# Both batches in one block: the first and third stage, the norms and the head of the fourth stage of a four-stage kernel

## The edit

The loops over batches in the first stage, the third stage and the head of the fourth are gone; `norm` takes several parts and does each of its steps for all of them in one block. In the first stage, GpSimd makes the first layer's two rotary tables. In the third, the tiles of both batches form one stream of 16, in turn; the scores use 32 rows of TensorE for each head group, with one masked query tile for all groups, and the banks of output and state are doubled.

```diff
-        def norm(tokens=None, features=None, rms=False, eps=1e-5, dst=None, scale=None, bias=None,
-                 residual=None):
+        def norm(*parts, rms=False, eps=1e-5):
...
+                    for k, part in enumerate(parts):
+                        for h in range(NH):
+                            statistics(k, part, range(4 * h, 4 * h + 4))
+                    for k, part in enumerate(parts):
+                        for h in range(NH):
+                            normalise(k, part, range(4 * h, 4 * h + 4))
...
+        def first_table(dst, src, k):
+            return nc.gpsimd.tensor_tensor(dst[:, :, :], src[:, :, :],
+                                           QKS[:, k, :].unsqueeze(1).to_broadcast([P, NT, 256]), ALU.mult)
...
# first stage
-            with nc.Fori(0, B) as b:
-                norm(tokens=x_tiles(b), dst=XS[:, :])
-                norm(features=XS, rms=True, eps=1e-6, dst=XN[:, :], scale=PA[:, 0:1])
+            norm(*[Part(tokens=x_tiles(b), dst=XSa[b][:, :]) for b in range(B)])
+            norm(*[Part(features=XSa[b], dst=XNa[b], scale=PA[:, 0:1]) for b in range(B)], rms=True, eps=1e-6)
...
+                    operands(0, 0)
+                    operands(0, 1)
+                    scan(0)
+                    operands(1, 0)
+                    residual(0)
+                    operands(1, 1)
+                    scan(1)
+                    residual(1)
...
+                @block.gpsimd
+                def _(pool):
+                    pool.wait_ge(tables_loaded, 3 * 16)
+                    first_table(COSL, COS0, 0)
...
+                    for i in range(UNITS):
+                        unit(i)
+                        if i % 3 == 1 and i > 3:
+                            output(i // 3 - 1)
+                    output(UNITS // 3 - 1)
...
# before the second stage
                 @block.sync
                 def _(sp):
-                    src = a["qks"][0:1, :, :].partition_broadcast(P)
-                    sp.dma_start(QKS[:, :, :], src.rearrange("p o k n -> p (o k) n")).then_inc(qks_dma.sem, 16)
-                    sp.wait_ge(qks_dma.sem, qks_dma.take(16))
...
-                    for k in range(2):
-                        make_table(nc.vector, 0, k)
+                    sp.wait_ge(wq_loaded, 16)
...
# after the second stage
-            with nc.Fori(0, B) as b:
-                with nc.Block() as block:
-                    @block.scalar
-                    def _(act):
-                        nc.scalar.activation(YT[:, :], XT[:, :, :].rearrange("p b s -> p (b s)")
-                                             [:, bass.ds(b * S, S)], ACT.Copy)
-                norm(features=YT, residual=x_batch(b))
+            norm(*[Part(features=XT[:, b, :], residual=x_batch(b)) for b in range(B)])
...
# third stage
-                    nc.vector.memset(QM, 0.0)
...
+                    def scores(i):
+                        t, b = i // B, i % B
+                        pe.wait_ge(qm_in.sem, qm_in.take())
+                        for pair in range(2):
+                            if i > 0:
+                                pe.wait_ge(a_in.sem, a_in.take())
+                            for g in (2 * pair, 2 * pair + 1):
+                                rows = slice(32 * g, 32 * g + 32)
+                                mm = nc.tensor.matmul(
+                                    PS[:, g, :].rearrange("p (j s) -> p j s", j=4),
+                                    KEk[b][rows, t * P:(t + 1) * P], QM[rows, i % 2, :, :],
+                                    start=True, stop=True, tile_position=(32 * g, 0))
+                            mm.then_inc(a_ps.sem, 1)
...
+                    for i in range(TILES):
+                        scores(i)
+                        if i < TILES - B:
+                            state(i)
+                        elif i < TILES:
+                            pe.wait_ge(bd_in.sem, bd_in.take())
+                        if i > 0:
+                            outputs(i - 1)
...
-                            for g in range(3):
-                                rows = slice(32 * g, 32 * g + 32)
-                                for j in range(4):
-                                    q = nc.scalar.activation(QM[rows, t % 2, g, j, :],
-                                                             QP[rows, t * P:(t + 1) * P], ACT.Copy,
-                                                             scale=HM[rows, j:j + 1])
+                        for j in range(4):
+                            q = nc.scalar.activation(QM[:, i % 2, j, :], QPk[b][:, t * P:(t + 1) * P], ACT.Copy,
+                                                     scale=HM[:, j:j + 1])
...
# head of the fourth stage
-            with nc.Fori(0, B) as b:
-                norm(tokens=x_tiles(b), dst=XN[:, :])
+            norm(*[Part(tokens=x_tiles(b), dst=XNk[b]) for b in range(B)])
```

More of the change, by code:

```diff
@@ L201, in _ @@
                 def _(pe):
[L202 to L213, removed]
+                    for k, part in enumerate(parts):
+                        if part.features is not None:
+                            for t in range(NT):
+                                tr = nc.tensor.transpose(bank_tiles(4 * k, t),
+                                                         part.features[:, t * P:(t + 1) * P], ident[:, :])
+                                if t % 4 == 3:
+                                    tr.then_inc(to_tokens.sem, 1)
+                    for k, part in enumerate(parts):
+                        if part.dst is not None:
+                            for t in range(NT):
+                                pe.wait_ge(ntok_in.sem, ntok_in.take())
+                                tr = nc.tensor.transpose(bank_tiles(4 * k + 2, t), NTOKk[k][:, t, :],
+                                                         ident[:, :])
+                                if t % 4 == 3:
+                                    tr.then_inc(nfeat_in.sem, 1)
                     ntok_in.settle(pe)
@@ L252, in _ @@
[L252 to L258, removed]
+                                nc.vector.tensor_scalar(NTOKk[k][:, t, :], part.source(k, t),
+                                                        rstdk[k][:, t:t + 1], None, ALU.mult)\
+                                    .then_inc(done.sem, 1)
+                            else:
+                                nc.vector.tensor_scalar(NTOKk[k][:, t, :], part.source(k, t),
+                                                        mvk[k][:, t, 0:1], rstdk[k][:, t:t + 1],
+                                                        ALU.subtract, ALU.mult).then_inc(done.sem, 1)
@@ new lines, in _ @@
+                    for k, part in enumerate(parts):
+                        for h in range(NH):
+                            statistics(k, part, range(4 * h, 4 * h + 4))
+                    for k, part in enumerate(parts):
+                        for h in range(NH):
+                            normalise(k, part, range(4 * h, 4 * h + 4))
+                    for k, part in enumerate(parts):
+                        if part.residual is not None:
+                            dve.wait_ge(res_in.sem, res_in.take(NT))
+                            nc.vector.tensor_tensor(part.residual, part.residual, NTOKk[k][:, :, :], ALU.add)
@@ L263, in _ @@
                 def _(pool):
[L264 to L268, removed]
+                    for k in range(len(parts)):
+                        for h in range(NH):
+                            cols = slice(4 * h, 4 * h + 4)
+                            pool.wait_ge(var_in.sem, var_in.take())
+                            nc.gpsimd.tensor_tensor(rstdk[k][:, cols], vek[k][:, cols], minus_half[:, 0:4],
+                                                    ALU.pow).then_inc(rstd_in.sem, 1)
                     var_in.settle(pool)
@@ L272, in _ @@
                 def _(act):
[L273 to L279, removed]
+                    for k, part in enumerate(parts):
+                        if part.dst is not None:
+                            for h in range(NH):
+                                act.wait_ge(nfeat_in.sem, nfeat_in.take())
+                                nc.scalar.activation(part.dst[:, h * HALF:(h + 1) * HALF],
+                                                     PS[:, 4 * k + 2 + h, :], ACT.Copy, scale=part.scale)
                     nfeat_in.settle(act)
@@ new lines, in mixed_layers_kernel, with _, operands, scan @@
+            norm(*[Part(tokens=x_tiles(b), dst=XSa[b][:, :]) for b in range(B)])
+            norm(*[Part(features=XSa[b], dst=XNa[b], scale=PA[:, 0:1]) for b in range(B)], rms=True, eps=1e-6)
+            with nc.Block() as block:
+                @block.tensor
+                def _(pe):
+                    for i in range(6 * B):
+                        b, h, k = i // 6, i // 3 % 2, i % 3
+                        if i >= 8:
+                            pe.wait_ge(gates_act.sem, i - 7)
```

(231 more changed lines are left out.)

451 lines of the change are left out of this document (167 added, 284 removed).

## The computation

```python
x = x + _layernorm(_L0_attn_ref(_layernorm(x)))   # first stage: gates, linear scan, gated feed-forward
x = x + _layernorm(_L0_ffn_ref(_layernorm(x)))    # second: 6 layers of local attention (16 heads, window 32) and feed-forward
x = x + _layernorm(_L1_attn_ref(_layernorm(x)))   # third: causal linear attention, 16 heads of 8
x = x + _layernorm(_L1_ffn_ref(_layernorm(x)))    # fourth: 8 experts, each takes its top 128 tokens of a batch

# first stage
x_scan = sigmoid(g) * tanh(v);  a = 0.001 + 0.998 * sigmoid(d)     # g, v, d = rmsnorm(x) @ W
x = x + linear_scan(x_scan, a)
x = x + silu(yn @ W_gate) * (yn @ W_up) @ W_out                    # yn = rmsnorm(x)

# third stage
q = softmax(q, axis=-1) * Hs ** (-0.5)
k_exp = exp(k - max(k, axis=2))
kv = cumsum(outer(k_exp, v), axis=2) / (cumsum(k_exp, axis=2) + 1e-09)
xo = einsum('bhtc,bhtcd->bhtd', q, kv)
```

## Where the time went without the edit

| | us |
|---|---|
| time, median of 3 | 2248.99 |
| profiled execution, its own time | 2254.9 |
| its span in the trace | 2253.1 |
| PE busy | 1972.8 (88%) |
| DVE busy | 1755.9 (78%) |
| ACT busy | 1446.8 (64%) |
| POOL busy | 1241.5 (55%) |

### One profiled run, no edit

One profiled execution on the slowest core, in us unless ns is written; L12 is line 12 of the kernel. 1 busy time (PEld: TensorE's weight loads), 2 busy tenths in 40 slices (PEclk: granted clock), 3 DMA queues, 4 the chain that ended last, 5 costly groups with the idle time before them and its releaser, 6 DMA issues. The chain is left out here.

```text
span 2253.1 us, 80350 instructions
## 1 busy us (share of the span) xinstructions
PE 1972.8 (88%) x33532; PEld 1478.1 (66%) x33532; DVE 1755.9 (78%) x3964; ACT 1446.8 (64%) x5172; POOL 1241.5 (55%) x869
## 2 busy tenths in 40 slices
PE   5549999999999999999999999999999946582577
PEld 2228868688686877868778686886868623241355
DVE  4569969799796987969789697997969657666644
ACT  2219959688695977959689596886959616250122
POOL 1118858578584886848768486784848411120000
PEclk8669999999999999999999999999999967785799
DMA  2001112121120211202122120211101000001000
GB/s 102 0 29 41 42 34 56 30 72 40 36 62 22 75 35 47 56 23 75 28 57 56 32 63 20 63 53 39 55 20 42 25 12 1 0 0 57 0 0 19
DMA packets 88153, 85.54 MB, mean 38 GB/s; under 512 B 15360, under 2 KB 82944, under 8 KB 87168
## 3 DMA queue, kind: packets, MB, share of 16 engines
q1 hardware_dynamic: 87808, 80.62, 12.6%
HBM read 25.51 MB, written 1.05 MB: 12 GB/s over the span
## 5 line engine op out<-in xcount | busy, mean ns | idle before, releaser
L999 POOL TENSOR_TENSOR RN<-N,minus_half 128x8 f32<-128x8 f32 x384 | 632.8, 1648 | 174.0 <-DVE N L927 174.0
L838 ACT ACTIVATE PB<-PS,NMX 128x64 f32<-128x64 f32 x1536 | 469.1, 333 | 30.0 <-DVE NMX L947 29.9
L597 PE MATMUL PS<-WQ,XS 128*128 128x256 f32 x1536 | 435.3, 406 | 14.6 <-SPq L541 12.9
L838 ACT ACTIVATION_READ_ACCUMULATOR PB<-PS,NMX 128x1 f32 x1536 | 343.9, 224 | 0.0
L597 PEld LDWEIGHTS PS<-WQ,XS 128*128 128x128 f32 x1536 | 261.8, 190 | 51.7 <-SPq L541 13.2
L994 POOL TENSOR_TENSOR RR<-R 128x512 f32<-128x512 f32 x192 | 244.8, 1275 | 78.6 <-DVE QK L957 78.6
L821 ACT ACTIVATE QKT<-PS 128x512 f32<-128x512 f32 x384 | 229.0, 596 | 89.0 <-PE PS L683 88.9
L994 POOL TENSOR_TENSOR RR<-R1B,R2B 128x512 f32<-128x512 f32 x192 | 244.6, 1274 | 70.8 <-DVE QK L957 70.8
L267 POOL TENSOR_TENSOR rstd<-ve,minus_half 128x4 f32<-128x4 f32 x40 | 40.5, 1012 | 403.3 <-DVE ve L237 349.4
L957 DVE SCALAR_TENSOR_TENSOR QK<-RN,RR 128x512 f32<-128x512 f32 x384 | 261.7, 682 | 0.6 <-POOL RR L994 0.6
L927 DVE TENSOR_REDUCE N<-SQ 128x8 f32<-128x512 f32 x384 | 259.9, 677 | 0.0
(11 more groups left out here) (212 smaller groups left out, 3665.1 us busy)
## 6 DMA issues: line engine op xcount, KB each, us to landing
VS<-XB SPq DMA_DIRECT2D x384, 96.0 KB, 2.1
VS<-XB SPq DMA_DIRECT2D x288, 32.0 KB, 2.0
WQ<-in_wqkv SPq DMA_DIRECT2D x40, 192.0 KB, 2.7
WO<-in_wo SPq DMA_DIRECT2D x6, 512.0 KB, 4.1
XS<-XT SPq DMA_DIRECT2D x10, 256.0 KB, 3.2
XS<-XT SPq DMA_DIRECT2D x10, 255.8 KB, 3.9
BIG<-in_wgu SPq DMA_DIRECT2D x1, 2048.0 KB, 8.4
W<-in_w SPq DMA_DIRECT2D x6, 341.0 KB, 3.2
```

Of the source, the lines that this page charges most:

```text
L597: mm = nc.tensor.matmul(PQ[:, m % 2, j * 256:(j + 1) * 256], XSb[b][:, t0:t0 + P], WQ[:, pair * 384:pair * 384 + 256], start=True, stop=True)
L838: ex = nc.scalar.activation(PB[:, g % 2, u, :], SC[:, h, DH * t:DH * t + DH], ACT.Exp, bias=NMX[:, u:u + 1], accum_out=PSUMS[:, g % 2, u:u ...
L999: nc.gpsimd.tensor_tensor(RN[:, g % 2, :], N2[:, g % 2, :], minus_half[:, :], ALU.pow)
```

## On the chip

Run time went down by 4.0%.

The changed kernel takes 2160.5 us (median of 4 runs, 2157.21 to 2162.26), the kernel before in the same comparison 2251.05 us: a ratio of 0.9596 with a 95% interval of 0.9577 to 0.9615, or 90.6 us less.

The account below looks back on a forecast made before the run. It saw the gain where VectorE and TensorE wait for each other, with TensorE setting the third stage's tile period. Terms 26 + 9 + 7 + 7 + 9 + 12 + 17 = 87 us, less 3, gave 2165 us (2145 to 2188).

Parts of the forecast that it names:

- First stage: First stage: two batches in one block fill VectorE's handover gaps, saving 26 us of 126.
- The feed-forward: First stage's feed-forward: two batches in one block fill gaps, about 5 us of the stage's 26.
- Between first and second stage: Before the second stage: scales' wait and two table products on VectorE go to an earlier load and GpSimd, 9 us.
- From the second to the third stage: After the second stage: the norm loses a copy and a gap, and a 3.5 us memset goes; 7 us.
- head of the fourth stage: Head of the fourth stage: twice 12.9 us becomes 19, saving 7 us.
- Third stage, norms and preparation: Third stage ahead of the tiles: norms and preparation save 9 us over both batches.
- Start and tail of the tile loop: Third stage: some 8 us of start and 5.90 of tail paid once instead of twice, 12 us.
- Tile loop: Third stage: 32-row scores run two at once, period falls from 5.08 to 4.0 us, 16 tiles save 17 us.
- blocks that collide: Whole kernel: denser blocks collide, taking 3 us off the summed saving of 87 us.
- The feared half clock: Third stage: no row-group overlap and TensorE at half clock, 10.8 us a tile, kernel about 2272; chance of slower 0.02.

## Review

### Why the prediction was right, and where a step of it failed

The prediction was 2165 us (2145 to 2188); measured were 2160.5 us. The main cause of the 90.6 us is that both batches' work now stands in the same blocks, so that each engine has the other batch's work while it would wait, and starts and tails of blocks are paid once. The second cause is the scores of the third stage on 32 rows of TensorE for each head group. Used alone in the kernel before, with the smaller query tile that they allow and without its memset, they brought 30.0 us (2251.7 to 2221.7 us). The other 60.6 us need the rest of the change; 9.2 of them lie ahead of the second stage, where the tables on GpSimd and an earlier load act, which leaves about 51 us for merging. With the 128-row score matmuls put back and all else changed, the smaller query tile too, the kernel took 2185.1 us: the geometry itself is worth 24.6 us. That merging removes waits is read from the two traces, not from a run that splits it: VectorE's idle time in the changed stretches fell from 148.5 to 87.4 us, and 12.8 of these 61.1 us lie in the tile loops with their tails, where the 32-row form acts as well.

Point by point, in the spans of the traces:

- First stage, 26 us forecast, 21.4 measured. The first norm gave 3.7 us (forecast 3), the second norm with gates and scan 11.3 (forecast 11), the third norm 4.7 (forecast 6), the last 1.7 (forecast 1). The feed-forward gave 0.1 us where 5 were forecast: two blocks of 17.1 and 16.8 us became one of 33.8 us. This step failed. It took VectorE's gaps in the block for slack, while TensorE was busy 16.07 of 17.1 us before and 31.42 of 33.8 us after, at a granted clock of 0.94 and 0.98. The rows (columns: stretch and its length, busy time of PE, PEld, DVE, ACT and POOL with the number of instructions, granted clock, DMA share, GB/s), the kernel before first:

```profile
49.10:66.20 17.10, 16.07 (x40) 7.17 (x39) 9.65 (x14) 2.98 (x5) 0.00 (x0) 0.94 0.00 0
...
67.00:100.80 33.80, 31.42 (x76) 13.83 (x75) 19.34 (x29) 6.57 (x11) 1.80 (x1) 0.98 0.00 0
```

With VectorE's four additions and the waits ahead of them left out, the block still took 33.2 us. So VectorE's additions do not set its length. In the changed kernel's block TensorE's rows of two records each start 0.86 us apart, one behind the other, which is 0.43 us for a record at full clock: the matmuls set the length, and merging cannot shorten them.
- Between first and second stage, 9 us forecast for the two tables on GpSimd and the earlier load of the scales, 9.2 measured. GpSimd makes the tables inside the gates' and feed-forward's blocks, and VectorE's busy time between the stages fell from 15.2 to 10.5 us, half of the gain; the rest is wait.
- From the second to the third stage, 7 us forecast, 6.3 measured; head of the fourth stage, 7 forecast, 5.6 measured.
- Third stage, norms and preparation: 9 us forecast, 11.6 measured, of which 7.7 are the norm up to the first reduction (20.2 us for two batches before, 12.5 after) and 3.9 the preparation. Here VectorE was busy nearly all the time, so little could be gained.
- Start and tail of the tile loop once instead of twice: 12 us forecast, 16.0 measured (start 16.0 to 4.5 us, tail 11.8 to 7.3 us). For the start the reason given was the wrong one. With the 32-row form alone and the batches still in a loop, each start was already down from 8.0 to 3.7 us, as the query tile is made by 4 copies on ScalarE instead of 12 and a product on VectorE. So 8.5 of the start's 11.5 us come from the smaller query tile, and only 3.0 from paying it once.
- Tile loop: 17 us forecast, 20.8 measured. The mechanism was right, and sizes in it were off: the period was put at 4.0 us, and it is 3.34. VectorE's terms had been added up to 3.9 us as if each waited for the one ahead, but they start one behind the other: two masks of 1.23 us each take 2.34 us together. TensorE's need had been put at 3.7 us, with scores that run two at a time, inferred from a cheap row of the second stage's 64-row matmuls; with the 32-row form alone a whole tile on TensorE took 2.9 us (1890.24 to 1893.15 us), with all four head groups of the scores at once in 1.07 us where the full form takes 3.44. In the changed kernel the scores take 1.69 us, because their second pair waits for a mask of VectorE, which sets the period. That the overlap is what shortens the tile is shown: 5.09 us a tile with 128 rows, 3.34 with 32. The Trainium skill's page "TensorE: Matmul & The Clock Gate", in its section "Why this matters for your kernels", says that matmuls in distinct row groups run concurrently and that a matmul of 32 rows alone takes as long as one of 128. The trace agrees: one record of the scores is 0.64 us long on average in the 32-row form and 0.62 in the full form, so it is the overlap that differs. The 20.8 us are less than 16 times the fall of the steady period (27.8 us), since the first two tiles of the changed kernel took 9.56 us, and the tiles at both ends of a batch were shorter than 5.08 us before; the mean tile went from 4.72 to 3.42 us.
- 3 us had been taken off for blocks that collide. Nothing of the kind shows: the second stage took 1655.14 and 1655.00 us. The last norm of the third stage, not in the sum, gave 1.8 us.

The errors went both ways, 5 us too much for the feed-forward and 4 each too little for the start with tail and for the tiles, and so the sum came out closer than its terms; that part is luck.

The feared half clock in the new tile loop came for its first two tiles only. The granted clock was 0.50 (the level of 1.2 GHz) over the first 9.7 us of tiles, with TensorE busy for 9.02 of them, and 0.99 over the next 40 us, with TensorE busy throughout. The first two tiles took 9.56 us where two later ones take 6.68.

### What to carry to other kernels

Before merging two loops into one stream, look for each block at which engine is full, not at the one that you watch for gaps: merging took idle time out of norms, scans and set-up (48 us of VectorE's, outside the tile loops, with what the earlier load and the smaller query tile gave) and nothing out of a block in which TensorE was already busy 94% of the time. Where a matmul's operand is mostly zeros by head, give each group of 32 rows its own matmul; with nothing merged this took the tile from 5.08 to 3.25 us, and it made the operand cheaper to build, which cut the start of each loop from 8.0 to 3.7 us. Once one engine runs without gaps, the order of independent tiles in the stream is free: all of one batch and then all of the other cost the same as in turn.

### What the hardware showed that was not expected

The addition of two SBUF tiles on VectorE that updates the state takes 0.29 us in some tiles and up to 1.07 in others. GpSimd's product for the values, in the changed kernel:

```profile
1882.24 1.27 POOL L1399 TENSOR_TENSOR R<-BIG,SQ 128x512 f32<-128x512 f32 x1 [2.00 <-ACTq L1383]
1885.64 1.27 POOL L1399 TENSOR_TENSOR R<-BIG,SQ 128x512 f32<-128x512 f32 x1 [2.13 <-ACTq L1383]
```

The second ends at 1886.91, and VectorE's addition begun at 1886.16 ends at 1887.06, 0.15 us behind it; VectorE's operation ahead of it, which has one input in PSUM and also runs beside the product (1885.85), keeps its 0.28 us. So the addition seems to wait until GpSimd is done, 0.5 to 0.6 us in each tile. With the 128-row scores put back, VectorE comes to the addition (1885.04, 0.29 us) just as GpSimd begins its product:

```profile
1885.04 1.41 POOL L1398 TENSOR_TENSOR R<-BIG,SQ 128x512 f32<-128x512 f32 x1 [3.68 <-ACTq L1382]
```

There the addition is not stretched in any tile, and the product is the longer one, 1.41 us instead of 1.27. TensorE sets the pace of that kernel, so it does not say what the changed one would gain. With the 32-row form alone, a tile with an addition of 0.38 us lasted 2.92 us and the next one, with 0.79 us, 3.57 us, so the loop follows it at least in part. The Trainium skill's page "SBUF — State Buffer", in its section on who interferes with whom, says that a VectorE instruction with two SBUF inputs contends with a GpSimd instruction that reads SBUF. The trace agrees, with 0.90 us beside the product and 0.29 us without it.
